# Attention block on 8 cores: variance about a pivot, halved weight loads, other x steps, and warm-up products of bf16 zeros

## The chip, the cores and the metric

One Trainium2 chip, all 8 cores. Each core works on two of the 16 images and needs nothing from the others. The metric is device time in microseconds of the slowest core, from the program's start to its end.

## The reference

```python
# x: (16, 256, 32, 32); groups of 32 channels; 8 heads of 32 channels; N = 1024 positions
mean = xg.mean(axis=(2, 3, 4)); var = xg.var(axis=(2, 3, 4))
xn = (xg - mean) * rsqrt(var + 1e-5) * scale + bias
q = wq @ xn + bq;  k = wk @ xn + bk;  v = wv @ xn + bv          # per image, 256x256 weights
attn = softmax(einsum('bhcn,bhcm->bhnm', q, k) / sqrt(32))
out = einsum('bhnm,bhcm->bhcn', attn, v)
return x + (wo @ out + bo)
```

## The kernel before

A core holds its two images in `xs` as two channel blocks (t = 0, 1) of 128 partitions by 1024 positions. "Halves" h are 512 positions; the four pairs (h, t) are `CHUNKS`, here called the quarters of x, counted (0,0), (0,1), (1,0), (1,1). Every product that has to be accurate is made of three fp32r products: a value is rounded (`xh`, `wh`, `part_h`) and its rest kept (`xl`, `wl`, `part_l`), and high x high, low x high and high x low are added up in PSUM. For x, ScalarE rounds a quarter (`round_x`, L493), and VectorE scales it again (`scale_x`, L611) and subtracts (`split_x`, L620).

Group norm is `statistics` (bn_stats per quarter, L585), `aggregate` (L591), the job "mean" (a product with `group_mean`, L970), the deviation from it and its square plus the variance (L742, L746), the job "var" (a product, L973), its drain (L751), a power on GpSimd (L422) and the `gains` (L596 to L601), which give gain and offset of x.

The attention of one image is 32 steps, numbered s; over both images T = 32 b + s. A step, or tile, is 128 keys for four heads and 512 queries. Per tile TensorE makes two pairs of scores (L995), ScalarE takes two exponentials of 128x1024 (L554) into `probs`, a ring of five, TensorE multiplies them with v (L1008), and the tiles of eight steps (a section) are added up for the softmax's denominators: the first two of a section by GpSimd (`acc_g`, L448, at the section's second step), the rest by VectorE (`add`, L767), the last ones by TensorE. The job "sums" (L901) multiplies the sum with ones; its drain is the `inverse` (L685 to L690) and `normalize_output` (L699 to L703) on VectorE.

Between the tiles, jobs are done by the hand-written lists `PROLOGUE`, `FIRST_JOBS` and `SECOND_JOBS`: entries (step, bank, job). q and k jobs (L935) are six products of 512 columns each and have a rounding on ScalarE (L467) and a `part_l` on VectorE (L721); v jobs (L836) are twelve products of 256 columns; "norm" and "bound" find out how large the scores can get, and `decide` (L640 to L662) sets the bound that the exponentials subtract. `row_maxima` is a branch on that decision on TensorE, VectorE and SyncE; with these inputs the else side is taken. All engines work through their programs in order. VectorE's order at step s is: drains of the jobs of step s-1, late adds, branch, statistics and gains of the next image, quarters of x whose step is s-1, the add of tile T-1. The second image's x is scaled and split in the first image's steps 12, 14, 17 and 18 (`X_STEPS` plus one), and ScalarE rounds it in 11, 13, 16 and 17.

SyncE issues nearly all transfers: first two quarters of x, then the four weights, whole, into the ring's last buffer, then head constants and the second image. TensorE starts with warm-up products of `group_mean` (fp32, 128 columns), which compute nothing that is used: four behind the first quarter of x, three behind the last, some around the jobs "mean" and "var".

## Time and profile before

| | us |
|---|---|
| median of 3 runs | 221.31 (221.26 to 221.32) |
| the profiled execution | 221.29 |
| its span, slowest core (7) | 219.5 |
| spans of all cores | 216.7 to 219.5 |
| TensorE, VectorE, ScalarE, GpSimd busy | 206.3, 170.3, 165.5, 58.2 |

The span runs from a core's first to its last instruction; what lies around it is in the run's time alone. Busy time is summed over the whole span.

### The profile page before, as it was taken

What the parts mean: (1) busy time and instruction counts of PE and PEld (TensorE: products, weight loads), DVE (VectorE), ACT (ScalarE), POOL (GpSimd) and SP (SyncE); (2) the same over time, 40 slices, a digit from 0 to 9 for tenths busy, and PEclk for the clock granted to TensorE, in tenths of its full rate; (3) what the DMA queues carried; (4) which work ended last, traced back from release to release, by engine and by line L of the source; (5) the groups of instructions that cost most, each with busy time, mean ns of one, the idle gap of its engine ahead of it and who ended that gap; (6) DMA issues with size and microseconds to landing.
All of it is one profiled execution on the core that took longest, in us unless ns stands there. A gap on an engine that the chain in (4) does not pass through costs nothing.

```text
span 219.5 us, 3350 instructions; the slowest of 8 cores (216.7 to 219.5 us)
## 1 busy us (share of the span) xinstructions
PE 206.3 (94%) x1234; PEld 108.7 (50%) x1234; DVE 170.3 (78%) x217; ACT 165.5 (75%) x182; POOL 58.2 (27%) x30
## 2 busy tenths in 40 slices
PE   2799999999998999989999999999999999999991
PEld 2577866555323535546655455554554334345340
DVE  2586554898799999993999399988997599298662
ACT  2256596999899779986888879995779599676700
POOL 8517744130800080005200260008000800440000
PEclk9999999999999999999999999999999999999999
DMA  7924550333400032323000043330020200000022
GB/s 140 342 97 174 213 191 3 143 145 136 153 1 0 3 143 96 145 83 113 0 4 0 0 148 143 145 143 3 0 99 35 61 3 1 0 0 3 32 63 96
DMA packets 10260, 18.12 MB, mean 83 GB/s; under 512 B 1280, under 2 KB 2304, under 8 KB 10240
## 3 DMA queue, kind: packets, MB, share of 16 engines
q1 hardware_dynamic: 9808, 17.33, 22.6%
q10 hardware_dynamic: 432, 0.53, 0.7%
q8 instruction: 12, 0.20, 0.4%
q14 instruction: 8, 0.07, 0.1%
HBM read 3.18 MB, written 2.10 MB: 24 GB/s over the span
## 4 chain that ended last, share of the span: by engine, by line
PE 48%; DVE 7%; ACT 5%; issue 5%; DVEq 0%; ACTq 0%
PE st L995 17%; PE po L1008 15%; PE pj L836 6%; ACT probs L554 5%; PE pj L901 3%; PE pj L935 3%; DVE acc_v L767 2%; DVE xl L620 1%; PE po L901 1%; PE pj L1067 1%; DVE scaled L611 1%; DVE part_l L721 1%; DVE scratch L685 1%; DVE xs L708 0%; PE pj L995 0%
## 5 line engine op out<-in xcount | busy, mean ns | idle before, releaser
L554 ACT ACTIVATE probs<-st,neg_bound 128x1024 f32<-128x1024 f32 x124 | 131.8, 1117 | 27.1 <-PE st L995 24.2
L767 DVE TENSOR_TENSOR acc_v<-acc_v,probs 128x2048 f32<-128x2048 f32 x34 | 77.8, 2288 | 2.9 <-ACT probs L554 1.1
L995 PE MATMUL st<-qs,ks 128*128 128x512 f32 x244 | 75.6, 422 | 1.6 <-ACT probs L554 1.3
L448 POOL TENSOR_TENSOR acc_g<-probs 128x1024 f32<-128x1024 f32 x16 | 38.3, 2417 | 118.3 <-ACT probs L554 118.3
L1008 PE MATMUL po<-probs,v 128*32 128x512 f32 x512 | 63.4, 600 | 0.0
L995 PEld LDWEIGHTS st<-qs,ks 128*128 128x128 f32 x244 | 40.2, 188 | 41.5 <-ACT probs L554 30.5
L1008 PEld LDWEIGHTS po<-probs,v 128*32 128x32 f32 x512 | 12.5, 108 | 29.0 <-issue 27.5
L767 DVE TENSOR_TENSOR acc_v<-acc_g,probs 128x2048 f32<-128x2048 f32 x8 | 18.3, 2284 | 2.9 <-POOL acc_g L448 2.9
L721 DVE SCALAR_TENSOR_TENSOR part_l<-pj,vec,part_h 128x512 fp32r<-128x512 f32 x12 | 9.0, 746 | 7.3 <-ACT part_h L467 7.3
L685 DVE STREAM_TRANSPOSE scratch<-pj 128x512 f32<-128x512 f32 x7 | 5.0, 713 | 11.5 <-PE pj L901 11.5
L1016 PE MATMUL st<-group_mean 128*128 128x128 f32 x26 | 7.6, 455 | 5.7 <-DMA xs<-x 5.4
L585 DVE BATCH_NORM_STATS2 bn<-xs 128x6 f32<-128x512 f32 x8 | 5.0, 682 | 6.2 <-DMA xs<-x 4.8
L1016 PEld LDWEIGHTS st<-group_mean 128*128 128x128 f32 x26 | 6.1, 326 | 6.4 <-issue 4.2
L493 ACT ACTIVATE xh<-xs,gn 128x512 fp32r<-128x512 f32 x8 | 6.2, 815 | 3.6 <-DVE gn L601 3.6
L467 ACT ACTIVATE part_h<-pj,vec 128x512 fp32r<-128x512 f32 x12 | 8.3, 689 | 0.8 <-PE pj L935 0.8
L417 POOL MEMSET ks<- 128x4096 f32 x2 | 7.0, 3514 | 5.2 <-DVE xl L620 5.2
L483 ACT ACTIVATE squares<-part_h 128x512 bf16<-128x512 f32 x13 | 8.4, 646 | 0.0
L620 DVE TENSOR_TENSOR xl<-scaled,xh 128x512 fp32r<-128x512 f32 x8 | 7.6, 961 | 0.1
L708 DVE SCALAR_TENSOR_TENSOR xs<-pj,out_bias,xs 128x512 f32<-128x512 f32 x8 | 5.8, 745 | 2.1 <-PE pj L836 1.3
L901 PE MATMUL pj<-acc_v,ones 128*32 128x512 f32 x56 | 7.4, 599 | 0.0
L417 POOL MEMSET qs<- 128x4096 f32 x2 | 7.0, 3516 | 0.1
L506 ACT ACTIVATE v<-pj 128x512 f32<-128x512 f32 x8 | 4.8, 602 | 2.5 <-PE pj L836 2.5
(147 smaller groups left out, 208.5 us busy)
## 6 DMA issues: line engine op xcount, KB each, us to landing
qs<-part_h SPq DMA_DIRECT2D x16, 256.0 KB, 2.5
ks<-part_h SPq DMA_DIRECT2D x12, 256.0 KB, 2.5
qs<-part_l SPq DMA_DIRECT2D x8, 256.0 KB, 2.5
ks<-part_l SPq DMA_DIRECT2D x6, 256.0 KB, 2.5
out<-xs SPq DMA_DIRECT2D x3, 512.0 KB, 4.3
xs<-x SPq DMA_DIRECT2D x1, 1024.0 KB, 7.5
ks<-oh SPq DMA_DIRECT2D x4, 256.0 KB, 2.5
xs<-x SPq DMA_DIRECT2D x2, 256.0 KB, 4.6
```

The source lines that it names most:

```text
L417: nc.gpsimd.memset(rows[:, g, :, :].bitcast(F32), value).then_inc(rows_set, 1)
L448: nc.gpsimd.tensor_tensor(acc_g[:, hs, :], probs[:, (T - 1) % RING, hs, :], probs[:, T % RING, hs, :], ALU.add).then_inc(added_g, 1)
L483: nc.scalar.activation(squares[:, n % 2, :], high[:, HALF * h:HALF * h + HALF].bitcast(F32), ACT.Square).then_inc(squared, 1)
L554: nc.scalar.activation(probs[:, T % RING, 2 * h:2 * h + 2, :], score_pairs[pair_of_scores(2 * T + h)], ACT.Exp, bias=neg_bound[:, g:g + 1] ...
L620: nc.vector.tensor_tensor(xl[:, t, hs], scaled[:, i % 2, :], xh[:, t, hs].bitcast(F32), ALU.subtract).then_inc(x_split, 1)
L721: nc.vector.scalar_tensor_tensor(out=low[:, hs], in0=bank[:, :], scalar=vec[:, BQ + int(kind == "k"), g:g + 1], in1=high[:, hs].bitcast(F3 ...
L767: nc.vector.tensor_tensor(acc_v[:, :, :], before[:, :, :], probs[:, T % RING, :, :], ALU.add).then_inc(added_v, 1)
L836: ins = nc.tensor.matmul(bank, lhs(a, t), rhs(c, t), start=i == 0, stop=i == len(terms) - 1)
L901: ins = nc.tensor.matmul(bank[D * j:D * j + D, :], ones[:, :], tile[:, j, :], start=start, stop=stop)
L995: ins = nc.tensor.matmul(score_pairs[pair_of_scores(k)][:, j, :], ks[:, g, 2 * e + j, P * m:P * m + P], qs[:, g, 2 * e + j, HALF * h:HALF ...
L1008: ins = nc.tensor.matmul(po[S % 2][D * j:D * j + D, :], v[:, T // STEPS % 2, m, P * g + D * j:P * g + D * j + D], probs[:, T % RING, j, :] ...
L1016: nc.tensor.matmul(st[0][:, 0, 0:P], group_mean[:, :], group_mean[:, :], start=True, stop=True)
```

## The change

- The pivot: the mean job takes the first halves' means (`bn[:, :, 0, 1]`), needs three of four statistics, and its result is a pivot and no longer the mean. The variance job makes up for it with four products in place of one (mean deviation, spread, eps, minus the mean deviation); its drain and the gains are rearranged so that x's first block can be started by its own offset.
- wq and wk are loaded, rounded and split in halves of 128 columns, the second halves behind wv.
- The third value job ("v", 2) is done in the prologue, ahead of the branch; the job "bias" goes to step 1 in its place.
- x's first two quarters are scaled and split by VectorE at step 16 instead of 12 and 14; the third and fourth stay at 17 and 18. The job sums(2) goes from step 18 to 17, so its drain goes from 19 to 18, ahead of the fourth quarter. Tile 18 is no longer added late.
- The products of the first q and k are interleaved.
- Warm-up products are of bf16 zeros with 256 columns: 14 behind the first quarter of x, then 4, 9, 3 and 5.
- At the end, the output block t = 0 is finished before the last products of t = 1.

```diff
-    (6, ("bias",)),
+    (6, ("v", 2, 1)),
 ]
...
-    (1, 6, ("v", 2, 0)), (2, 7, ("v", 3, 0)), (3, 6, ("q", 0, 1, 0)),
+    (1, 7, ("bias",)), (2, 7, ("v", 3, 0)), (3, 6, ("q", 0, 1, 0)),
...
-    (17, 6, ("q", 0, 0, 1)), (18, 7, ("sums", 2)), (19, 6, ("k", 1, 0, 1)), (20, 7, ("norm", "q", 0, 0, 1)),
+    (17, 6, ("q", 0, 0, 1)), (17, 7, ("sums", 2)), (19, 6, ("k", 1, 0, 1)), (20, 7, ("norm", "q", 0, 0, 1)),
...
-LATE_TILES = (18,)
+LATE_TILES = ()
...
+X_SPLIT_STEPS = (16, 16, 17, 18)
+WEIGHTS = [("q", 0), ("k", 0), "v", ("q", 1), ("k", 1)]
...
-            for n, w in (("q", wqT), ("k", wkT), ("v", wvT), ("o", woT)):
-                sp.dma_start(raw[n], w.rearrange("(t p) o -> p t o", p=P)).then_inc(w_loaded[n], 16)
+            for n, w, g in (("q", wqT, 0), ("k", wkT, 0), ("v", wvT, None), ("q", wqT, 1), ("k", wkT, 1), ("o", woT, None)):
+                columns = slice(0, C) if g is None else slice(P * g, P * g + P)
+                sp.dma_start(raw[n][:, :, columns], w.rearrange("(t p) o -> p t o", p=P)[:, :, columns])\
+                    .then_inc(w_loaded[n if g is None else (n, g)], 16)
...
+                for t in range(CT):
+                    nc.vector.scalar_tensor_tensor(out=gn[:, OFFSET, t:t + 1], in0=gn[:, TMP, t:t + 1],
+                                                   scalar=gn[:, RSTD, t:t + 1], in1=vec[:, GN_BIAS, t:t + 1],
+                                                   op0=ALU.mult, op1=ALU.add).then_inc(offset_ready, 1)
+                    if t == 0:
+                        nc.vector.tensor_tensor(gn[:, GAIN, :], gn[:, RSTD, :], vec[:, GN_SCALE, :], ALU.mult)\
+                            .then_inc(gain_ready, 1)
...
-                    nc.vector.tensor_scalar(gn[:, VAR, :], bank[:, 0:CT], EPS, None, ALU.add).then_inc(job_drained, 1)
+                    for t in range(CT):
+                        nc.vector.tensor_scalar(gn[:, VAR, t:t + 1], bank[:, t:t + 1], bank[:, 2 * CT + t:2 * CT + t + 1],
+                                                bank[:, CT + t:CT + t + 1], ALU.mult, ALU.add).then_inc(var_ready, 1)
...
-                        if s - 1 in X_STEPS:
-                            scale_x(bd.b + 1, X_STEPS.index(s - 1))
-                            split_x(bd.b + 1, X_STEPS.index(s - 1))
+                        for i in range(len(CHUNKS)):
+                            if s == X_SPLIT_STEPS[i]:
+                                scale_x(bd.b + 1, i)
+                                split_x(bd.b + 1, i)
...
+                for i in range(2):
+                    product(i, 0, 0, 0)
+                    product(i, 1, 0, 0)
+                product(0, 0, 0, 1)
+                product(0, 1, 0, 1)
+                product(0, 0, 1, 0)
+                product(1, 0, 0, 1)
+                product(0, 0, 1, 1).then_inc(job_filled, 1)
+                product(1, 1, 0, 1)
+                product(1, 0, 1, 0)
+                product(1, 0, 1, 1).then_inc(job_filled, 1)
...
-                    pe.wait_ge(gn_link, 1 + (CT + 3) * (bd.b + 1) + CT)
-                    ins = nc.tensor.matmul(bank[:, 0:CT], group_mean[:, :], mv[:, :, 0], start=True, stop=True)
+                    pe.wait_ge(stats_link, len(CHUNKS) * (bd.b + 2) - 1)
+                    ins = nc.tensor.matmul(bank[:, 0:CT], group_mean[:, :], bn[:, :, 0, 1], start=True, stop=True)
...
-                    ins = nc.tensor.matmul(bank[:, 0:CT], group_mean[:, :], gn[:, SPREAD, :], start=True, stop=True)
+                    nc.tensor.matmul(bank[:, 0:CT], group_mean[:, :], gn[:, DEV, :], start=True, stop=True)
+                    nc.tensor.matmul(bank[:, CT:2 * CT], group_mean[:, :], gn[:, SPREAD, :], start=True, stop=False)
+                    nc.tensor.matmul(bank[:, CT:2 * CT], group_mean[:, :], eps[:, :], start=False, stop=True)
+                    ins = nc.tensor.matmul(bank[:, 2 * CT:3 * CT], minus_group_mean[:, :], gn[:, DEV, :],
+                                           start=True, stop=True)
...
-                    nc.tensor.matmul(st[0][:, 0, 0:P], group_mean[:, :], group_mean[:, :], start=True, stop=True)
-
+                    nc.tensor.matmul(st[0][:, 0, 0:HALF // 2], squares[:, 0, 0:P], squares[:, 0, 0:HALF // 2],
+                                     start=True, stop=True)
+            pe.wait_ge(zeros_set, 1)
+            pe.wait_ge(x_first[0][0], 16)
+            warm_up(14)
             pe.wait_ge(constants, 1 + P // D)
-            pe.wait_ge(x_first[0][0], 16)
-            warm_up(4)
-            pe.wait_ge(x_first[CT - 1][NH - 1], 16)
-            warm_up(3)
...
                 if job == ("mean",):
-                    warm_up(1)
+                    warm_up(4)
                 elif job == ("var",):
-                    warm_up(2)
+                    warm_up(9)
                     pe.wait_ge(rstd_ready, 1)
-                    warm_up(1)
+                    warm_up(3)
                     pe.wait_ge(offset_ready, 1)
-                    warm_up(2)
+                    warm_up(5)
...
             for t in range(CT):
                 out_terms(pj[t][:, :], t, 1, hs, SPLIT_TERMS[:2])
-            pe.wait_ge(o_split, ALL_SECTIONS)
-            for t in range(CT):
+                pe.wait_ge(o_split, ALL_SECTIONS)
                 out_terms(pj[t][:, :], t, 1, hs, SPLIT_TERMS[2:]).then_inc(job_filled, 1)
```

## Rows read from the trace of the kernel before

**Rows 1.** The cores: span and mean granted TensorE clock.
```profile
core 0: 216.7 us, clock 1.000
core 7: 219.5 us, clock 1.000
```
**Rows 2.** Busy time by stretch, core 7, with its columns.
```profile
core 7: us, PE busy (x) PEld busy (x) DVE busy (x) ACT busy (x) POOL busy (x), PEclk, DMA share, GB/s
60.00:80.00 20.00, 18.91 (x116) 7.65 (x112) 19.48 (x24) 18.71 (x21) 3.54 (x2) 1.00 0.01 4
```
**Rows 3.** Timeline of core 0, ScalarE: exponentials of tiles 0 and 16.
```profile
start us, us, engine line op out<-in xcount [idle before <-releaser]
25.52 2.12 ACT L554 ACTIVATE probs<-st,neg_bound 128x1024 f32<-128x1024 f32 x2 [1.20 <-SPq L368]
...
70.64 2.12 ACT L554 ACTIVATE probs<-st,neg_bound 128x1024 f32<-128x1024 f32 x2 [1.17 <-issue]
```
**Rows 4.** Timeline of core 7, the start up to x's rounding.
```profile
7.17 1.88 DVE L585 BATCH_NORM_STATS2 bn<-xs 128x6 f32<-128x512 f32 x3 [2.38 <-DMA xs<-x]
...
9.41 0.50 PEld L970 LDWEIGHTS pj<-mv,group_mean 128*128 128x128 f32 x2 [0.66 <-DVE mv L591]
...
10.04 0.16 DVE L742 TENSOR_TENSOR gn<-mv,pj 128x2 f32<-128x2 f32 x1 [0.68 <-PE pj L970]
...
11.26 0.16 DVE L751 TENSOR_SCALAR gn<-pj 128x2 f32<-128x2 f32 x1
...
13.28 2.93 ACT L493 ACTIVATE xh<-xs,gn 128x512 fp32r<-128x512 f32 x4 [3.63 <-DVE gn L601]
```
**Rows 5.** Timeline of core 7: two pairs of products, the first exponential.
```profile
17.16 1.05 PE L935 MATMUL st<-xh,wkh 128*128 128x512 f32 x2
...
19.76 0.63 PE L935 MATMUL po<-xh,wkl 128*128 128x512 f32 x2
...
27.21 2.12 ACT L554 ACTIVATE probs<-st,neg_bound 128x1024 f32<-128x1024 f32 x2 [1.20 <-SPq L368]
```
**Rows 6.** Timeline of core 1: the mean product's weights, a later pair.
```profile
10.25 0.30 PEld L970 LDWEIGHTS pj<-mv,group_mean 128*128 128x128 f32 x2 [0.45 <-DVE mv L591]
...
17.92 1.05 PE L935 MATMUL st<-xh,wkh 128*128 128x512 f32 x2
```
**Rows 7.** Timeline of core 7: scores of tile 1, exponentials of tile 10.
```profile
29.38 0.73 PE L995 MATMUL st<-qs,ks 128*128 128x512 f32 x2 [0.27 <-ACT probs L554]
...
56.86 2.12 ACT L554 ACTIVATE probs<-st,neg_bound 128x1024 f32<-128x1024 f32 x2 [0.81 <-PE st L995]
```
**Rows 8.** Timeline of core 7, 69 to 95 us, around the x steps.
```profile
69.04 0.22 DVE L640 TENSOR_REDUCE head_largest<-pj 128x8 f32<-128x64 f32 x1
...
71.55 1.17 PE L995 MATMUL st<-qs,ks 128*128 128x512 f32 x4 [0.73 <-ACT probs L554]
72.33 2.12 ACT L554 ACTIVATE probs<-st,neg_bound 128x1024 f32<-128x1024 f32 x2 [1.17 <-issue]
...
75.97 0.54 DVE L611 TENSOR_SCALAR scaled<-xs,gn 128x512 f32<-128x512 f32 x1
...
76.46 5.19 POOL L448 TENSOR_TENSOR acc_g<-probs 128x1024 f32<-128x1024 f32 x2 [17.18 <-ACT probs L554]
...
76.55 2.86 DVE L620 TENSOR_TENSOR xl<-scaled,xh 128x512 fp32r<-128x512 f32 x1
...
79.99 1.95 DVE L611 TENSOR_SCALAR scaled<-xs,gn 128x512 f32<-128x512 f32 x1
...
81.97 0.69 DVE L620 TENSOR_TENSOR xl<-scaled,xh 128x512 fp32r<-128x512 f32 x1
...
82.58 0.71 DVE L685 STREAM_TRANSPOSE scratch<-pj 128x512 f32<-128x512 f32 x1
82.71 0.62 PE L935 MATMUL pj<-xh,wkh 128*128 128x512 f32 x2
...
85.55 0.69 DVE L703 TENSOR_TENSOR ol<-scratch,oh 128x512 fp32r<-128x512 f32 x1
...
94.61 0.73 PE L935 MATMUL pj<-xh,wqh 128*128 128x512 f32 x2 [0.69 <-DVE part_l L721]
```
**Rows 9.** Timeline of core 7: the last residuals.
```profile
214.64 1.41 DVE L708 SCALAR_TENSOR_TENSOR xs<-pj,out_bias,xs 128x512 f32<-128x512 f32 x2 [0.79 <-PE pj L1067]
```

More of the change, by code:

```diff
@@ L215, in values_until @@
 def values_until(bd, step):
-    return 2 + sum(j[0] == "v" for i in range(bd.b) for _, _, j in JOBS[i]) + \
+    return 3 + sum(j[0] == "v" for i in range(bd.b) for _, _, j in JOBS[i]) + \
         sum(j[0] == "v" for s, _, j in bd.jobs if s <= step)
@@ L430, in _ @@
             shift_rows_of(0)
-            rstd(Before.drained(("var",)))
+            rstd(0)
             pool.wait_ge(x_split, len(CHUNKS))
@@ L450, in _ @@
                     if s == RSTD_STEP and not bd.last:
-                        rstd(bd.drained(("var",)))
+                        rstd(bd.b + 1)
         @block.scalar
@@ L527, in _ @@
             round_part(Before, *firsts[3])
+            for piece in WEIGHTS[3:]:
+                round_weight(piece)
             copy_values(Before, ("v", 0, 1), Before.number(("v", 0, 1)) - 1)
@@ L774, in _ @@
                 drain(Before, job, Before.number(job) - 1)
-                if job == ("mean",):
-                    split_weight("q")
-                elif job == ("var",):
-                    split_weight("k")
-                    dve.wait_ge(vec_loaded, 16)
+                if job == ("var",):
+                    for piece in WEIGHTS[:2]:
+                        split_weight(piece)
                     gains(0)
@@ L789, in _ @@
                     split_weight("v")
+            for piece in WEIGHTS[3:]:
+                split_weight(piece)
             row_maxima(0)
@@ L837, in three, with first_products, product @@
                 return ins
+            def first_products(p):
+                parts_of = [(kind, wh[kind], wl[kind], banks[BANK[p + i]]) for i, kind in enumerate("qk")]
+                for i in range(len(parts_of)):
+                    bank_free(p + i)
+                done = {}
+                def product(i, a, c, t):
+                    kind, high, low, bank = parts_of[i]
+                    if a == 0 and c == 0:
+                        pe.wait_ge(weights_rounded, WEIGHTS.index((kind, 0)) + 1)
+                        pe.wait_ge(x_rounded, t + 1)
+                    elif a == 1:
+                        pe.wait_ge(weights_split, WEIGHTS.index((kind, 0)) + 1)
+                    else:
+                        pe.wait_ge(x_split, t + 1)
+                    done[i] = done.get(i, 0) + 1
+                    return nc.tensor.matmul(bank[:, :], (high, low)[a][:, t, 0:P], (xh, xl)[c][:, t, 0:HALF],
+                                            start=done[i] == 1, stop=done[i] == len(SPLIT_TERMS) * CT)
+                for i in range(2):
[9 more added lines that the diff above has]
+                product(1, 0, 1, 1).then_inc(job_filled, 1)
             def first_scores(e):
@@ L889, in row_maxima @@
                     if G == 0:
-                        for e in range(2):
-                            value_tile(pj[1], 1, e)
+                        for i in range(1, 3):
+                            for e in range(2):
+                                value_tile(pj[i % 2], i, e)
                         for e in range(2):
```

88 lines of the change are left out of this document (54 added, 34 removed).

## Prediction

> **What bounds the kernel now.** I read the cores' spans first [rows 1]: 216.7 us on core 0, 219.5 on core 7, the profiled one, and the execution took 221.29 us, so 1.8 us lie around the span. The median of the runs is 221.31, so the sum is made against 221.3 without a correction. The windows come next [rows 2]: between 60 and 80 us VectorE is busy 19.48 of 20 us and TensorE 18.91. TensorE is the busiest engine over the span, but here VectorE is the full one, and this is where the x steps are edited. Two places matter: the chain up to the first exponential, and this stretch. What happens between them and behind them was compared across cores: core 0's first exponential starts 1.69 us ahead of core 7's (25.52 against 27.21), and its tile 16's does too (70.64 against 72.33) [rows 3, 5, 8], so what the start gains is carried on whole.
>
> In the start [rows 4] the statistics of the last three quarters of x run from 7.17 to 9.05 us, the mean product begins at 9.41 behind the aggregation, the deviation starts at 10.04, the variance's drain at 11.26, and the first rounding of x at 13.28. Each is released by the one before. Behind that come the products of q and k [rows 5]. A pair of 512-column products takes 1.05 us at 17.16 and 0.63 at 19.76, the starts of successive products 0.43 and 0.235 us apart. That is 1.2 and 2.4 columns per ns: TensorE runs the first nine or ten of twelve products at the lower of its two levels although its mean granted clock is printed as 1.000 [rows 1]. The first exponential starts at 27.21, that is 13.93 us after x's first rounding.
>
> **The start, part by part.** (1) The pivot. The mean product now uses the first half's means and needs only three statistics, so it is done when the aggregation is; the deviation starts where the mean product does now, about 9.40, instead of at 10.04, 0.64 us gained. (2) The variance job grows from one small fp32 product to four, so six more passes. A pass's weight load takes 0.25 us at the low level (two in 0.50 [rows 4]) and 0.15 at the high one (two in 0.30 on core 1 [rows 6]): 0.9 to 1.5 us more. (3) Its drain has two operations ahead of GpSimd instead of one, and the gains need two instead of three; at 0.19 us apart they cancel. The weight splits leave the space between mean and variance, but are done during GpSimd's power, which they fill about exactly; if they stick out it costs 0.1. Together x is first rounded 0.25 us later at the high level, 0.85 at the low one.
>
> (4) The warm-up products and the new order of q's and k's. If the level is high when the products start, nine or ten of them save 0.2 us each, 1.9 us. The interleaved order lets k follow q within 0.7 us, and ScalarE (x's four roundings 2.93 us, then wv) is free by then. So the sum of this part lies between -2.1 and -1.7 with the high level. On the cores that rose early (0 and 4) less is left, but they don't set the end. If the level is low, five products of 256 columns (0.21 us each, half of the 0.43) behind the offset reach past the first rounding by 0.3 to 0.6 us, and nothing is gained: +0.5 with (2). Core 1 in the same profile shows both outcomes: after fourteen uninterrupted fp32 warm-ups its mean product loads in 0.30 instead of 0.50 [rows 6], yet at 17.92 its pairs took 1.05 again. A level once reached can be lost before it is used. I take the start at -1.5 us: the high level on most cores, with 0.25 paid in (2) and the slowest core a little worse than the profiled one.
>
> (5) Halved weights: a rounding and a split of half the columns are half as long; two more of each are done late, on ScalarE and VectorE before the second tile, where both have waits (ScalarE is released for the first tile only by the branch). Two more loads delay the other image's x by one us on SP's queue, needed 15 us later. At nothing; the bound is 0.3 us if ScalarE's copy of the first values is late. (6) The third value job moves ahead of the branch and the bias job into step 1. TensorE's sum is unchanged, and the 0.27 us for which it waits between the scores of tile 1 [rows 7] are filled: -0.27. (7) The second image's variance job in step 4 has the same six passes more, in a stretch where TensorE sets the pace (the exponential of tile 10 waits 0.81 us for it [rows 7]): 6 x 0.13 = +0.8. (8) At the end the output of tile t=0 is finished before t=1's products. Both residuals start behind all products, 1.41 us for two from 214.64 [rows 9]; now the first has two of t=1's products less ahead of it (2 x 0.235), and the second follows 0.7 behind it: -0.3.
>
> **The x steps.** Now VectorE scales and splits x's first two quarters at steps 12 and 14, 1.2 us each, ahead of adds; afterwards both at 16. So the bound's decision, 69.04 now [rows 8], comes 1.19 earlier, at 67.85. TensorE restarts 2.51 us behind it (71.55), so it could at 70.36, but it is busy until about 70.75. Gain 0.8: the scores of tile 16 at 70.75, its exponential at 71.5, tile 17's at 74.5, and GpSimd's first addition, which follows tile 17's first half, at 75.66 instead of 76.46.
>
> VectorE meanwhile: between decision and third quarter stand now two adds and quarter two; afterwards two adds and quarters one and two, 1.19 more, behind a decision 1.19 earlier. So the third quarter's scaling comes up at 75.97, as now. And here is the price. The rows show what a meeting with GpSimd's addition costs: the split that starts at 76.55, 0.09 us after the addition, takes 2.86 us instead of 0.69, and the scaling at 79.99 takes 1.95 instead of 0.54; it ends 0.28 us after GpSimd does [rows 8]. Transposes and operations that read PSUM are not held up. Of the third quarter one operation escapes today; with the addition waiting since 75.66 both meet it: scaling to 78.7, GpSimd's second addition then takes its turn to 81.2, split to 81.8.
>
> The fourth quarter suffers more from the order than from this. Sums(2) is moved to step 17 and drained at 18 ahead of the fourth quarter. Its inverse and normalisation take 3.66 us (82.58 to 86.24 [rows 8]). Queued: part_l to 82.5, sums to 86.2, quarter four to 87.4. TensorE reaches k of step 19 at 82.2 (82.71 now, -0.8 for tile 16, +0.3 because q waits for quarter two) and its sixth product at 83.4, needs that quarter, and waits 3.9 us; behind it stand the scores of tile 20, and behind those ScalarE. Today the quarter is ready at 82.66 and the job starts at 82.71. Tiles 20 onward: -0.8 + 0.3 + 3.9 - 0.7 (the wait at 94.61 [rows 8], gone because VectorE is less in arrears) = +2.7; I take +2.6.
>
> The Trainium skill (SBUF — State Buffer, "SBUF: two separate sides") says that VectorE and GpSimd share a port pair and that whoever starts first holds it for the whole instruction. The measured 2.86 and 1.95 us agree. By that rule the third quarter would be held twice, as in the sum.
>
> **Sum.** 221.3 - 1.5 - 0.27 + 0.8 - 0.3 + 2.6 = 222.6 us.
>
> **Rivals.** A, the forecast: the third quarter meets both additions, level high at the start: 222.6, its own range 221.9 to 223.6; chance 0.42.
> B: the third quarter meets only one. It does if its scaling starts ahead of GpSimd's addition, which decides at 0.3 us of tile 17, or if the split slips in between the two additions. Then it is done at 79.4, the fourth at 84.95, TensorE waits 1.5, and tiles behind come 0.4 later: 220.4. For it: the 0.09 us by which today's race is lost; against it: GpSimd waits from 75.66. 0.28, from 219.6 to 221.4, so mostly faster.
> C, the other side: no addition in the way, because VectorE keeps the port over its back-to-back operations, or tile 17 is late enough. The third is ready at 77.2, the fourth at 83.7, the wait is 0.3, and the 0.7 at 94.61 is saved as well: -1.1 in place of +2.6, 218.9. For it: VectorE is left 3.6 us less held than today, and its adds are all done when the quarters start. Against: 2.86 and 1.95 on every core. It decides for faster as soon as the wait of step 19 is under 1.5 us. 0.24.
> D: A with a level still low when q's products start, so the warm-ups don't do what they are there for: -1.5 becomes +0.5, 224.6. 0.06.
>
> **Numbers.** Range 218.8 to 223.9: it reaches from C to A's upper side, adding 0.3 for the level on single cores; outside stay D and the tails of C and A. About 0.2% (0.44 us) is what a measurement of this kernel tells from no change. Slower: A and D, 0.48 and a bit of B, 0.50. Faster: C 0.22, B 0.20, 0.42. Same: what is left of B and C, 0.08.
>
> **What would show it.** Right: pairs of L935-like products 0.47 us apart from the first; the deviation starting at once behind the aggregation; four small products in the variance job; ScalarE's tile 16 without its 1.17 us gap; a scaling and a split of the second image's third quarter over 2 us each, a split of the fourth behind L703, and TensorE idle 4 us between the scores of tiles 19 and 20. Wrong: all four splits at 0.69 us with the fourth quarter done before TensorE needs it; products 0.43 apart at the start; or a TensorE that falls back to the low level behind the 4 us wait, which would add up to 1.5 us.

## The result, and the profile after

The changed kernel is slower by more than the forecast's range: 228.04 us in the median of four runs against 221.28, ratio 1.0236 (95% 1.0152 to 1.0319). Timed once more in the last experiment it took 227.73 against 221.7, ratio 1.0275 (1.0246 to 1.0304). Ratios here leave out disturbed executions, medians don't, so where the two differ the ratio decides. The first profiled execution took 226.08 us, with spans of 218.8 to 224.3 us.

Cores differ in when their x arrives: the aggregation of the statistics starts anywhere from 7.8 to 10.6 us over these profiles, whatever the kernel. So I cut each core's time at events and average each stretch over eight cores: from the aggregation to x's first rounding (X), to the first exponential of a tile (T0, T1, ...), to the end.

| stretch, us, mean of 8 cores | before | changed | changed, again | forecast of the difference |
|---|---|---|---|---|
| aggregation to X | 4.17 | 4.28 | 4.52 | +0.25 (0.85 at the low level) |
| X to T0 | 13.46 | 12.36 | 12.37 | about -1.75, so that the start is -1.5 |
| T0 to T1 | 2.48 | 3.85 | 4.28 | -0.27 |
| T4 to T5 (variance job) | 3.15 | 3.82 | 3.82 | +0.8 |
| T15 to T16 | 3.30 | 2.53 | 2.53 | -0.8 |
| T17 to T19 | 7.17 | 7.63 | 7.63 | +0.3 |
| T19 to T20 | 2.58 | 6.08 | 6.09 | +3.9 |
| T20 to T21 | 2.94 | 4.01 | 4.71 | none |
| T21 to T24 | 9.01 | 8.10 | 8.10 | -0.7 |
| T63 to the end | 12.04 | 11.80 | 12.34 | -0.3 |
| aggregation to the end | 209.28 | 213.59 | 215.51 | +1.3 |

Stretches that are not listed changed by 0.15 us or less. The last one scatters by itself: 11.6 to 12.6 us over the cores of the kernel before.

**The x steps.** First VectorE and GpSimd in core 7's timeline, 67 to 88 us (start, duration, engine, line, operation; in brackets the idle time in front and its releaser). They answer to [rows 8].

```profile
67.84 0.22 DVE L667 TENSOR_REDUCE head_largest<-pj 128x8 f32<-128x64 f32 x1
...
75.36 0.69 DVE L646 TENSOR_TENSOR xl<-scaled,xh 128x512 fp32r<-128x512 f32 x1
75.97 2.61 DVE L637 TENSOR_SCALAR scaled<-xs,gn 128x512 f32<-128x512 f32 x1
78.61 2.76 DVE L646 TENSOR_TENSOR xl<-scaled,xh 128x512 fp32r<-128x512 f32 x1
81.30 0.74 DVE L748 SCALAR_TENSOR_TENSOR part_l<-pj,vec,part_h 128x512 fp32r<-128x512 f32 x1
81.96 0.70 DVE L712 STREAM_TRANSPOSE scratch<-pj 128x512 f32<-128x512 f32 x1
...
85.52 0.54 DVE L637 TENSOR_SCALAR scaled<-xs,gn 128x512 f32<-128x512 f32 x1
86.10 0.69 DVE L646 TENSOR_TENSOR xl<-scaled,xh 128x512 fp32r<-128x512 f32 x1
```
```profile
75.75 5.08 POOL L464 TENSOR_TENSOR acc_g<-probs 128x1024 f32<-128x1024 f32 x2 [16.47 <-ACT probs L574]
```

The third quarter is scaled 6.90 us behind tile 15 (69.07), where the forecast has 6.93, and 0.22 us behind the start of GpSimd's addition. Scaling and split take 2.61 and 2.76 us instead of 0.54 and 0.69. That the 75.97 agrees to the hundredth is luck: by the forecast's own terms all of this should have stood 0.97 us earlier, for what start and variance job were to give (-1.5 - 0.27 + 0.8). Behind scaling and split come part_l, the drain of sums(2), and only then the fourth quarter, ready at 86.8. TensorE in the same stretch:

```profile
82.40 0.62 PE L1006 MATMUL pj<-xh,wkh 128*128 128x512 f32 x2
...
83.33 0.40 PE L1006 MATMUL pj<-xl,wkh 128*128 128x512 f32 x1
86.84 0.50 PE L1006 MATMUL pj<-xl,wkh 128*128 128x512 f32 x1 [3.11 <-DVE xl L646]
87.19 1.09 PE L1071 MATMUL st<-qs,ks 128*128 128x512 f32 x4
88.21 3.56 PE L1084 MATMUL po<-probs,v 128*32 128x512 f32 x16
```

The sixth product waits 3.11 us for that split. Then comes what the sum left out: sixteen products with v take 3.56 us at 88.21, and 1.92 at 79.52 ahead of the wait. That is the low one of the two levels, 1.2 instead of 2.4 GHz. ScalarE waits for both:

```profile
71.61 2.12 ACT L574 ACTIVATE probs<-st,neg_bound 128x1024 f32<-128x1024 f32 x2 [0.42 <-issue]
...
87.47 0.69 ACT L483 ACTIVATE part_h<-pj,vec 128x512 fp32r<-128x512 f32 x1 [3.20 <-PE pj L1006]
88.05 2.12 ACT L574 ACTIVATE probs<-st,neg_bound 128x1024 f32<-128x1024 f32 x2
...
92.53 2.13 ACT L574 ACTIVATE probs<-st,neg_bound 128x1024 f32<-128x1024 f32 x2 [1.84 <-PE st L1071]
```

Tile 16 has lost most of its gap (0.42 where [rows 8] have 1.17). Tile 20 comes 5.91 us behind tile 19 instead of 2.58, and tile 21 4.47 behind tile 20 instead of 2.94. The fall isn't certain: in the first profile cores 1 and 5 kept 1.000 and have 2.8 us from T20 to T21, core 7 has 4.5. When the kernel was run again all eight fell, 4.4 to 5.2 us each. Core 4 of that profile, by windows:

```profile
core 4: us, PE busy (x) PEld busy (x) DVE busy (x) ACT busy (x) POOL busy (x), PEclk, DMA share, GB/s
80.00:90.00 10.00, 6.89 (x44) 3.32 (x37) 9.76 (x12) 5.24 (x6) 3.41 (x2) 1.00 0.22 81
90.00:100.00 10.00, 10.00 (x59) 4.28 (x58) 9.01 (x7) 8.10 (x10) 0.00 (x0) 0.83 0.31 116
100.00:110.00 10.00, 10.00 (x67) 5.73 (x68) 4.38 (x6) 8.18 (x10) 2.64 (x2) 1.00 0.33 122
```

TensorE is busy 6.89 of 10 us in the stretch with the wait and granted 0.83 in the next.

**The start.** Core 7 of the first profile, answering to [rows 4, 5]:

```profile
6.78 3.07 PE L1092 MATMUL st<-squares 128*128 128x256 bf16 x14 [6.78 <-DMA xs<-x]
...
9.19 0.28 DVE L615 BATCH_NORM_AGGREGATE mv<-bn 128x2 f32<-128x12 f32 x2
...
9.69 0.28 PE L1041 MATMUL pj<-bn,group_mean 128*128 128x2 f32 x2
...
10.01 0.16 DVE L770 TENSOR_TENSOR gn<-mv,pj 128x2 f32<-128x2 f32 x1 [0.53 <-PE pj L1041]
...
10.60 0.38 PE L1045 MATMUL pj<-gn,group_mean 128*128 128x2 f32 x2 [0.17 <-DVE gn L774]
...
11.29 0.36 PE L1048 MATMUL pj<-gn,minus_group_mean 128*128 128x2 f32 x2
...
13.40 2.94 ACT L510 ACTIVATE xh<-xs,gn 128x512 fp32r<-128x512 f32 x4 [3.42 <-DVE gn L626]
...
14.90 0.39 PE L894 MATMUL st<-xh,wkh 128*128 128x512 f32 x1
...
15.13 0.40 PE L894 MATMUL st<-xh,wkl 128*128 128x512 f32 x1
...
22.82 0.41 PE L1037 MATMUL pj<-by_head,ones 128*128 128x64 f32 x2
...
24.53 1.16 PE L911 MATMUL st<-qs,ks 128*128 128x512 f32 x4 [1.31 <-issue]
...
25.35 2.12 ACT L574 ACTIVATE probs<-st,neg_bound 128x1024 f32<-128x1024 f32 x2 [1.27 <-PE st L911]
```

The pivot was to free the deviation from waiting, yet it still waits, 0.53 us for the mean product. The 14 warm-up products stand in front of that product in TensorE's program, begin only when x's first quarter lands, and last until 0.7 us behind the start of the aggregation. So here the mean product starts 0.50 us behind that start (0.34 in the kernel before) and the deviation 0.82 (0.96). It is the same on cores 1, 2 and 4 of this profile and on four cores of the second. Only on the other four, where x's first quarter comes earlier against the rest, does the mean product start 0.48 us ahead of the aggregation and the deviation 0.39 behind it.

The products of q and k start 0.23 us apart from the first, so the level is high and the bound's product comes 9.42 us behind X. But now the first scores (L911) stand idle for 1.31 us. What they wait for is named on a core where that record is complete (core 4, the same profile):

```profile
24.40 1.17 PE L911 MATMUL st<-qs,ks 128*128 128x512 f32 x4 [1.28 <-DMA ks<-ol]
```

It is the landing of k's low part in `ks`. Everything up to the bound became faster, that chain (drain, issue on SyncE, transfer) did not. In the mean of eight cores and counted from X, the bound's product comes at 9.68 us instead of 11.11. The transfer of k's low part is issued at 8.01, where it was 8.08, and has landed at 11.43, where it was 10.70: before, the landing was hidden behind the bound, now it is last. From issue to landing it takes 3.42 us instead of 2.62. In every kernel with the changed start the mean is 3.28 to 3.66, also with the old warm-ups (3.28), with the value job moved back (3.41) and without the pivot (3.66); with the old start it is 2.62 to 2.64. Which edit lengthens it is not shown; of the start's edits the halved weights and the interleaved order were never undone. In TensorE's program the next value jobs stand behind the scores, so nothing fills the wait. The profile of the changed kernel run again (the last experiment) shows the worst of it, on core 4:

```profile
25.59 1.60 PE L911 MATMUL st<-qs,ks 128*128 128x512 f32 x4 [1.23 <-issue]
...
26.99 0.63 PE L874 MATMUL pj<-wvh,xh 128*128 128x256 f32 x2
...
29.54 0.40 PE L874 MATMUL pj<-wvh,xh 128*128 128x256 f32 x2
```

Pairs of 256 columns take 0.63 us at 26.99 and 0.40 at 29.54: the low level again, T1 5.16 us behind T0.

### The profile page after: what moved, and what is told of

It reads as the page before. It is cut to its first block, busy times and chain, and to the rows that moved or that the text cites. A ratio compares the mean times of both kernels' runs of the same rounds, so it can differ in the third digit from the quotient of the medians.

```text
span 224.3 us, 3422 instructions; the slowest of 8 cores (218.8 to 224.3 us)
## 1 busy us (share of the span) xinstructions
PE 208.0 (93%) x1255; PEld 108.1 (48%) x1255; DVE 175.4 (78%) x228; ACT 165.8 (74%) x184; POOL 55.7 (25%) x30
## 4 chain that ended last, share of the span: by engine, by line
PE 71%; DVE 8%; ACT 8%; issue 6%; DMA 5%; SPq 1%; DVEq 0%; ACTq 0%
PE st L1071 23%; PE po L1084 21%; PE pj L874 8%; ACT probs L574 7%; PE pj L1006 6%; PE pj L972 4%; DVE acc_v L804 3%; PE st L1092 3%; DMA xs<-x 3%; DMA qs<-part_l 2%; DVE scaled L637 2%; PE po L972 1%; PE pj L1146 1%; PE st L894 1%; DVE xs L735 1%
## 5 line engine op out<-in xcount | busy, mean ns | idle before, releaser
L1084 PE MATMUL po<-probs,v 128*32 128x512 f32 x512 | 65.0, 613 | 0.0
L1092 PE MATMUL st<-squares 128*128 128x256 bf16 x35 | 7.5, 400 | 6.6 <-DMA xs<-x 6.6
L1092 PEld LDWEIGHTS st<-squares 128*128 128x128 bf16 x35 | 5.0, 150 | 8.3 <-issue 6.6
L1006 PE MATMUL pj<-xl,wkh 128*128 128x512 f32 x12 | 4.0, 404 | 3.1 <-DVE xl L646 3.1
L874 PE MATMUL pj<-wvh,xh 128*128 128x256 f32 x32 | 6.7, 290 | 0.0
```

The lines of the kernel that those rows point to most:

```text
L874: ins = nc.tensor.matmul(bank, lhs(a, t), rhs(c, t), start=i == 0, stop=i == len(terms) - 1)
L1006: ins = nc.tensor.matmul(bank[:, :], w[a][:, t, P * g:P * g + P], (xh, xl)[c][:, t, HALF * h:HALF * h + HALF], start=i == 0 and t == 0, st ...
L1084: ins = nc.tensor.matmul(po[S % 2][D * j:D * j + D, :], v[:, T // STEPS % 2, m, P * g + D * j:P * g + D * j + D], probs[:, T % RING, j, :] ...
L1092: nc.tensor.matmul(st[0][:, 0, 0:HALF // 2], squares[:, 0, 0:P], squares[:, 0, 0:HALF // 2], start=True, stop=True)
```

## The experiments

**One: the x steps back.** The changed kernel with the old steps for x and sums(2).

```diff
-X_SPLIT_STEPS = (16, 16, 17, 18)
+X_SPLIT_STEPS = (12, 14, 17, 18)
-LATE_TILES = ()
+LATE_TILES = (18,)
-    (17, 6, ("q", 0, 0, 1)), (17, 7, ("sums", 2)), ...
+    (17, 6, ("q", 0, 0, 1)), (18, 7, ("sums", 2)), ...
```

> The changed kernel with the x steps of the kernel before (12, 14, 17, 18, sums(2) at 18, tile 18 late); all else changed. Theory (the x steps cost the time, by the wait at step 19 and the low clock behind it): tile 19 to tile 20 falls from 5.9 to 2.6 us and tile 20 to 21 from 4.5 to 2.9, the granted clock is 1.00 from 80 to 100 us, tile 16's exponential has its wait of 1.17 us again; about 4.5 us less than the changed kernel, 221.0 to 222. Rival (the clock is lower because of the warm-up products or the denser start, whatever the x steps): tile 20 to 21 stays over 4 us on most cores and the time stays above 223.5.

222.77 us, ratio 1.0051 (1.0030 to 1.0071). T19 to T20 is 2.58 us again, T20 to T21 2.94. T1 to the end takes 189.52 us, where the changed kernel has 193.10 and 194.34: the x steps with what follows them cost 3.6 and 4.8 us, the second with 0.55 of the last stretch in it, which scatters. What is left, 0.5% over the kernel before, lies in the rest of the change.

**Two: the x steps alone,** in the kernel before.

> The kernel before with nothing but the new x steps (16, 16, 17, 18, sums(2) at 17, tile 18 not late). Theory: tile 16 starts 0.8 us earlier behind tile 15, both operations of the third quarter take over 2 us, TensorE waits 3 us for the fourth quarter, tile 19 to 20 takes 5.9 us and 20 to 21 4.4; from tile 10 on 3.6 us more than before, less 0.0 elsewhere: 224.5 to 226. Rival (warm-ups or the start are the cause): 221 to 222, as the two waits trade places.

225.36 us, ratio 1.0166 (1.0146 to 1.0187): most of the loss, but in another place. On most cores TensorE waits in step 17 (T17 to T18 8.8 us) and no longer in 19 (2.58). Core 7, VectorE, GpSimd and TensorE:

```profile
76.73 2.87 DVE L623 TENSOR_TENSOR xl<-scaled,xh 128x512 fp32r<-128x512 f32 x1
79.53 2.58 DVE L614 TENSOR_SCALAR scaled<-xs,gn 128x512 f32<-128x512 f32 x1
```
```profile
76.71 5.12 POOL L451 TENSOR_TENSOR acc_g<-probs 128x1024 f32<-128x1024 f32 x2 [16.42 <-ACT probs L557]
```
```profile
79.66 0.50 PE L939 MATMUL pj<-xl,wqh 128*128 128x512 f32 x1 [2.55 <-DVE xl L623]
...
80.97 1.87 PE L905 MATMUL pj<-probs,ones 128*32 128x512 f32 x8
```

GpSimd started 0.02 us ahead of the second quarter's split, so the split of quarter two was held instead of that of quarter three, and q's job of step 17 waited for it; the eight products at 80.97 take 1.87 us instead of 1.04, low level again. Core 5 went the other way and has its wait in step 19 (6.3 us). From T17 to T21 that is 4.6 us more than before on core 7 and 5.6 on core 5, so there is a price whichever quarter loses the race.

**Three: the fourth quarter ahead of the drain of sums(2).**

```diff
-X_SPLIT_STEPS = (16, 16, 17, 18)
+X_SPLIT_STEPS = (16, 16, 17, 17)
```

> The changed kernel with the fourth quarter at step 17, ahead of the drain of sums(2); the port is met as before. Theory with both parts (held operations, and the drain of 3.6 us ahead of the fourth quarter): the third quarter is still split at 81.3, the fourth at 82.5, just about when TensorE needs it (82.4 to 83.3); tile 19 to 20 takes 2.6 to 3.2 us, no low clock: about 4.5 us less than the changed kernel, 221 to 222. Rival (the held operations alone cost it): the wait stays at 2 us or more and the time at 224 or more.

224.56 us, ratio 1.0092 (1.0057 to 1.0128). T19 to T20 falls from 6.08 to 3.50 and T20 to T21 to 2.83, so no core falls to the low level there; the 0.91 us of T21 to T24 are lost again (9.01). The order of the queue alone takes 2.6 of the 3.5 us away. That doesn't leave 0.9 for the two meetings: taken away alone, in experiment five, they are worth 2.7, since it takes both to make the fourth quarter so late. The 221 to 222 us that were expected were not reached, as T1 to T63 is still 1.3 us over the kernel before (0.67 of them the variance job) and the start is late.

**Four: the wait filled.** 28 bf16 products of zeros with 256 columns at the head of k's job in step 19.

```diff
+                    if bd is BODIES[0] and job == ("k", 1, 0, 1):
+                        for _ in range(28):
+                            nc.tensor.matmul(bank[:, 0:HALF // 2], fillers[:, 0:P], fillers[:, :], start=True, stop=True)
```

> The changed kernel with 28 products of bf16 zeros (256 columns) at the head of k's job of step 19, which fill the 3.1 us in which TensorE waits for the fourth quarter. The wait itself stays. Theory (the low clock comes from TensorE standing idle in that wait): tile 19 to 20 stays near 5.9 us, tile 20 to 21 falls from 4.5 to 2.9, the granted clock of 80 to 100 us is 1.00, the time 1.5 us less and its spread smaller. Rival (the clock is lowered for another cause, such as the load of all cores): 20 to 21 stays at 4.5 us.

225.59 us, ratio 1.0178 (1.0121 to 1.0235). T19 to T20 stays at 5.91, since the wait is only filled; T20 to T21 is 2.83 on all eight cores. TensorE on core 7:

```profile
84.27 3.23 PE L1002 MATMUL pj<-fillers 128*128 128x256 bf16 x28
...
90.05 1.92 PE L1089 MATMUL po<-probs,v 128*32 128x512 f32 x16
```

1.92 where the changed kernel has 3.56. So the low level comes with the idle time in front of it, and costs 1.2 us in the mean of the first profile and 1.9 in that of the second.

**Five: GpSimd later.** The same steps as in the change, but GpSimd's addition at tile 17 waits for the third quarter's split.

```diff
+                            if T == 17 and h == 0:
+                                pool.wait_ge(x_split, len(CHUNKS) + 3)
                             pool.wait_ge(exp_done, 2 * T + h + 1)
```

> The changed kernel with one wait more: GpSimd's addition of tile 17 starts when the second image's third quarter is split. Theory (held operations, then the drain of sums(2)): scaling and split of the third quarter take 0.54 and 0.69 us and end at 77.2 on a core like the profiled one, the drain of sums(2) ends near 82.5, the fourth quarter is split at 83.7, TensorE waits 0.3 us for it, tile 19 to 20 takes 2.9 us, 20 to 21 2.9: 4 to 4.5 us less than the changed kernel, 221.3 to 222.3. Rival (the order alone is the cause, the held operations are hidden): a wait of 2 us or more stays in step 19.

223.33 us, ratio 1.0069 (1.0037 to 1.0101). Both operations of the third quarter are short, GpSimd starts 0.7 us later than in the change and takes no longer, and TensorE idles 0.57 us in front of k's sixth product instead of 3.11 (0.3 was expected):

```profile
75.06 0.55 DVE L639 TENSOR_SCALAR scaled<-xs,gn 128x512 f32<-128x512 f32 x1
75.65 0.69 DVE L648 TENSOR_TENSOR xl<-scaled,xh 128x512 fp32r<-128x512 f32 x1
```
```profile
76.42 4.74 POOL L466 TENSOR_TENSOR acc_g<-probs 128x1024 f32<-128x1024 f32 x2 [18.04 <-DVE xl L648]
```

T19 to T20 is 3.37, T20 to T21 2.83, T21 to T24 8.10. T1 to the end takes 189.3 us where the change has 193.1 and the kernel before 189.2, and 0.67 of that is the variance job: without the meetings with GpSimd the x steps lose nothing.

**Six: the old warm-ups,** in the kernel of experiment one (fp32, 4 + 3 ahead of the mean job, then 1, 2, 1 and 2).

> The changed kernel with the x steps of before and the fp32 warm-up products of before; to be held against the run with the x steps back alone. Theory: TensorE is at the low level when q's products start, the first exponential starts 1.2 to 2 us later (26 to 28 us), but the second tile only 0.5 to 1 us later, because with the new warm-ups TensorE stands in front of the landing of k's low part; time 0.3 to 1 us more. Rival (the bf16 warm-ups do nothing for the end): the same time as with the x steps back.

224.13 us, ratio 1.0101 (1.0061 to 1.0141). That is 0.5% over experiment one, but the intervals overlap, so the time alone doesn't tell them apart. The stretches do: the aggregation to X takes 5.01 us instead of 4.22 and X to T0 13.10 instead of 12.03. Up to T0 the bf16 warm-ups gain 1.9 us.

**Seven: the third value job back in step 1,** in the kernel of experiment one.

> The changed kernel with the x steps of before, and the third value job back in step 1 with the bias job ahead of the branch; against the run with the x steps back alone. Theory A (TensorE does value jobs 1 and 2 one after the other between the scores of tiles 0 and 1, so the job moved there costs its own 1.4 us less the bias job's 1.0 at tile 1, given back in step 1): tile 0 to 1 falls from 3.9 to 3.4 us, tile 2 is at the same place, time within 0.3 us. Theory B (the move itself costs the 1.4 us by which tile 1 stands behind): tile 2 comes 1 us or more earlier, time 1 us less.

223.46 us, ratio 1.0108 (1.0043 to 1.0173), which its interval doesn't tell from experiment one. In the stretches the sum is 0.27 us shorter (209.50 against 209.77); T0 to T1 is 3.50 instead of 4.00 and still 1 us over the kernel before. The moved job isn't what makes tile 1 late, and it gains nothing.

**Eight: a value job ahead of the first scores,** in the kernel of experiment one.

```diff
-                elif job == ("v", 1, 1):
+                elif job == ("v", 2, 1):
                     products_of_first_step()
```

> The changed kernel with the x steps of before, and the value job 1 ahead of the first scores instead of behind; against the run with the x steps back alone. Theory (TensorE stands 1.3 us for the landing of k's low part with a value job queued behind the scores): the value job fills the wait, the first exponential is 0 to 0.4 us later, tile 1 about 1.0 us earlier, everything behind it too, no low level behind the wait: 221.3 to 222.0, that is 1 us less. Rival (the wait is not in TensorE's way, because ScalarE or the branch set tile 1): no change.

221.4 us, ratio 1.0016 (0.9997 to 1.0035). T0 to T1 is 2.48 to 2.51 us on all eight cores, as in the kernel before, and X to T1 15.18 us instead of 16.03. The job fills the wait:

```profile
24.96 0.40 PE L874 MATMUL pj<-wvh,xh 128*128 128x256 f32 x2
...
25.67 1.09 PE L911 MATMUL st<-qs,ks 128*128 128x512 f32 x4
```

**Nine: all four quarters, then GpSimd.** Experiments three, five and eight together, the wait of GpSimd now for the fourth split.

```diff
-X_SPLIT_STEPS = (16, 16, 17, 18)
+X_SPLIT_STEPS = (16, 16, 17, 17)
+                            if T == 17 and h == 0:
+                                pool.wait_ge(x_split, len(CHUNKS) + 4)
```

> The changed kernel with all four quarters of the second image's x scaled and split by VectorE ahead of GpSimd's addition: quarters three and four both at step 17, GpSimd's first addition of that section waits for the fourth split, and value job 1 is ahead of the first scores. Theory (the x steps lose only by meetings with GpSimd's addition and by the fourth quarter standing behind the drain of sums(2); the start loses only by the wait for k's low part): all splits take 0.69 us, tiles 19 to 20 and 20 to 21 are 2.6 and 2.9 us apart, tile 24 starts about 69.2 us behind tile 0 (70.4 with the old x steps, 69.8 before), and the time is 220.3 us, 0.4% under the kernel before. Rival (holding GpSimd back has a price of its own, because VectorE's next add needs GpSimd's sum): that add and the ring of five buffers hold ScalarE up by 1 us or more and the time is 221.4 or above.

220.35 us, ratio 0.9946 (0.9933 to 0.9959): the first version faster than the kernel before. T19 to T20 is 2.58, T20 to T21 2.94, T21 to T24 8.10. VectorE and GpSimd on core 7:

```profile
78.51 0.69 DVE L648 TENSOR_TENSOR xl<-scaled,xh 128x512 fp32r<-128x512 f32 x1
...
81.55 0.69 DVE L728 TENSOR_TENSOR scratch<-po,scratch 128x512 f32<-128x512 f32 x1
82.28 2.05 DVE L730 CAST oh<-scratch 128x512 fp32r<-128x512 f32 x1
```
```profile
79.28 4.76 POOL L466 TENSOR_TENSOR acc_g<-probs 128x1024 f32<-128x1024 f32 x2 [19.24 <-DVE xl L648]
```

There still is a meeting, but a harmless one. The operation at 81.55, which reads PSUM, is not held. The cast at 82.28 is, and takes 2.05 us instead of 0.43, with nothing that is urgent behind it. The Trainium skill (SBUF — State Buffer, "SBUF: two separate sides") lets the one that starts first keep the shared port pair for its instruction; the held cast, and the race of 0.02 us in experiment two, agree.

**Ten: one product less in the variance job.** In the kernel of experiment nine, deviation and spread are multiplied together.

```diff
-                    nc.tensor.matmul(bank[:, 0:CT], group_mean[:, :], gn[:, DEV, :], start=True, stop=True)
-                    nc.tensor.matmul(bank[:, CT:2 * CT], group_mean[:, :], gn[:, SPREAD, :], start=True, stop=False)
+                    nc.tensor.matmul(bank[:, 0:2 * CT], group_mean[:, :],
+                                     gn[:, DEV:SPREAD + 1, :].rearrange("p k t -> p (k t)"), start=True, stop=False)
```

> The same kernel, but the variance job multiplies deviation and spread in one product of four columns instead of two of two columns, in the start and in step 4: two passes less in each. Theory (what the variance job costs is passes of TensorE, 0.15 us each in the start and 0.13 in the body, six more than before): 0.3 us less in front of x's first rounding and tiles 4 to 5 are 3.55 us apart instead of 3.82, 0.55 us together, 219.8. Rival (the added 0.7 us of step 4 comes from the drain, whose operations stand in VectorE's way, or from the new gains, and not from TensorE): tiles 4 to 5 stay 3.8 us apart and the time is within 0.1 us of the kernel that it is compared with.

220.17 us, ratio 0.9942 (0.9923 to 0.9962), against experiment nine within the intervals. T4 to T5 is 3.59 instead of 3.82, and on the fastest cores the aggregation to X is 3.56 instead of 3.79: 0.23 us in either place for one product of two passes. The theory holds in the stretches. The time didn't show the whole of it: tile 1 came up to 0.6 us late again on some cores.

**Eleven: the repaired x steps alone,** in the kernel before.

> The kernel before with nothing changed but the x steps, and these as in the run with all four quarters: quarters one to four at 16, 16, 17, 17, sums(2) at 17, no late tile, GpSimd's addition behind the fourth split. Theory: the x steps themselves are a gain once nothing stands in the quarters' way, because the decision comes 1.2 us earlier: tile 16's wait gone (-0.8), the wait at 94.61 gone (-0.7), 220.0 us. Against the run with everything of the change it shows what start, variance job and end are worth: by the tile starts -0.4 together, so 0.3 to 0.5 us between the two. Rival (the old steps are as good as any, since TensorE is the bound behind tile 20): within 0.2% of the kernel before, 221.3.

220.92 us, ratio 0.9965 (0.9953 to 0.9977), less gained than the 220.0 that were expected. T15 to T16 and T21 to T24 give 0.77 and 0.91 us back, but T17 to T19 costs 0.83 more (8.00 against 7.17), because q of step 17 waits for the second quarter's split, which stands at 76.60 now. T1 to T63 is 0.70 us shorter than in the kernel before.

**Twelve: without the pivot.** Experiment nine with the jobs mean and var, their drains and the gains as before the change.

```diff
-                    pe.wait_ge(stats_link, len(CHUNKS) * (bd.b + 2) - 1)
-                    ins = nc.tensor.matmul(bank[:, 0:CT], group_mean[:, :], bn[:, :, 0, 1], start=True, stop=True)
+                    pe.wait_ge(gn_link, 1 + GN_LINKS * (bd.b + 1) + CT)
+                    ins = nc.tensor.matmul(bank[:, 0:CT], group_mean[:, :], mv[:, :, 0], start=True, stop=True)
...
-                    nc.tensor.matmul(bank[:, 0:CT], group_mean[:, :], gn[:, DEV, :], start=True, stop=True)
-                    nc.tensor.matmul(bank[:, CT:2 * CT], group_mean[:, :], gn[:, SPREAD, :], start=True, stop=False)
-                    nc.tensor.matmul(bank[:, CT:2 * CT], group_mean[:, :], eps[:, :], start=False, stop=True)
-                    ins = nc.tensor.matmul(bank[:, 2 * CT:3 * CT], minus_group_mean[:, :], gn[:, DEV, :],
-                                           start=True, stop=True)
+                    ins = nc.tensor.matmul(bank[:, 0:CT], group_mean[:, :], gn[:, SPREAD, :], start=True, stop=True)
```

> The kernel with all four quarters ahead of GpSimd's addition and value job 1 ahead of the first scores, but with the jobs mean and var, their drains and the gains as they were before the change (mean of the aggregated statistics, one product in the variance job); warm-ups, halved weights, order of products and end are the changed ones. Theory (the pivot loses more by its six passes than it gains by starting 0.64 us early): x's first rounding is on average no later, 0.0 to 0.3 us earlier, tiles 4 to 5 are 3.14 us apart instead of 3.82, and the time is 219.5 us, 0.7 to 0.9 under the kernel that it is compared with. Rival (the pivot is worth its passes, as its start outweighs step 4): x is first rounded 0.6 us or more later, which eats the 0.68 of step 4, and the time stays at 220.3.

219.3 us, ratio 0.9906 (0.9885 to 0.9926), the best of all. The aggregation to X takes 3.81 us instead of 4.45 and T4 to T5 3.15 instead of 3.82, so the pivot costs 0.64 us in the start and 0.67 in the body. On the fastest cores it is 3.79 against 3.52: there the level is high and the mean product early, and the pivot still loses. On the slowest it is 5.21 against 3.93, with the level low and the mean product held by the warm-ups besides. The variance job of experiment nine's core 7, where the level was low, shows the cost of the products:

```profile
10.70 0.55 PE L1047 MATMUL pj<-gn,group_mean 128*128 128x2 f32 x2
...
11.97 0.57 PE L1050 MATMUL pj<-gn,minus_group_mean 128*128 128x2 f32 x2
```

The four products start 0.42 us apart, 0.23 at the high level (10.60 to 11.29 for three on core 7 of the changed kernel). Three of them are 1.27 or 0.69 us. The earlier deviation wins 0.57 (0.39 behind the aggregation's start instead of 0.96) on the cores where the warm-ups are out of the way, and at most 0.14 on the others.

**Thirteen: the changed kernel again,** unedited.

> The changed kernel once more, nothing edited, so that the experiments can be held against more than four of its runs. If its loss is the one of the first traces, it takes 226.0 us, 2.1% over the kernel before; if the first figures were of an unlucky few, it takes 224.7 or less, as tile starts that vary by core would allow, and the experiments gain that much less on it.

227.73 us, ratio 1.0275. Its stretches are in the table above. The loss is real and rather larger than first seen. Of the 1.9 us more from the aggregation to the end 0.7 is T20 to T21, as every core fell to the low level behind the wait of step 19, 0.7 is the stretch up to T1, and 0.5 the last one.

## Why the prediction was wrong

The forecast named the wait that made the kernel slower, and placed and sized it well. It missed the time because the start gained nothing by tile 1 and because the low level behind the wait was not in the sum. From the aggregation to the end the forecast is +1.3 us, measured are +4.3 in the first profile and +6.2 in the second.

- "What the start gains is carried on whole": this is the step that failed. The comparison of cores 0 and 7 behind it held between cores of one kernel, whose stretches from X on are alike. In the changed kernel the order of arrivals is another. T0 is 1.1 us earlier in the mean behind X (2.0 on core 7), T1 0.3 to 0.7 later. The sum had -1.5 and -0.27, the stretches to T1 give +0.38 and +1.06: 2.1 to 2.8 us missed. I had asked what hides each edit, but not which transfer becomes late once the products are early. Experiment eight shows what the wait does: with it filled, the aggregation to T1 takes 19.40 us, 1.1 to 1.8 less than in the changed kernel (20.49, 21.17). But that is only 0.7 under the kernel before (20.11), not 1.77. The missing 1 us has no experiment of its own. The rows show three things: the pivot's lead is absent on half the cores, the fast cores gain little behind X (core 0 takes 12.75 us to T0 before and 12.40 in experiment eight), and on single cores the level is still low when q's products start (core 6 of experiment eight, 0.43 us apart from 14.92, and 13.91 us from X to T0).
- Its parts: (1) to (3) the pivot, forecast at +0.25 to +0.85, measured +0.11 and +0.35 in the mean, with experiment twelve's +0.64 for the pivot alone; the rest of the start's edits, warm-ups among them, give a part of that back. So the total is near, but one step under it failed: (1) has the mean product done when the aggregation is and 0.64 us gained on every core. The warm-ups of (4), in front of it, take this away on four of eight cores (0.14 gained on core 7); where they don't it is 0.57. The products of (2) cost 0.69 to 1.27 us (forecast 0.9 to 1.5). (4) Warm-ups and order: forecast between -2.1 and -1.7 at the high level; the bound's product comes 11.59 us behind X on core 7 before and 9.42 after, -2.17. So TensorE's products gave what was forecast, and experiment six confirms the warm-ups' part. The first exponential got only 1.10 us of it in the mean, because the scores then waited for k's low part. The slow cores of before gained most of it, the fast ones (12.75 us from X to T0) little, as was said.
- (5) Halved weights, at nothing: not shown. On core 7 the copy of the first values is released by TensorE with 0.23 us idle ahead of it, not late by ScalarE's two new roundings. But they were never undone alone, and they are one of the two edits left that can have lengthened the transfer of k's low part by 0.8 us.
- (6) The third value job, forecast at -0.27: experiment seven gives +0.3 or nothing.
- (7) The body's variance job, forecast at +0.8: +0.67, from T4 to T5 on every core.
- (8) The end, forecast at -0.3: the last residual begins 7.56 us behind T63 on core 7, 7.77 before. That is -0.2, and the mean of the last stretch scatters by more; this edit wasn't undone alone either.
- The x steps, forecast at +2.6: tile 16 -0.77 (forecast -0.8), q's wait and the moved sums +0.46 (+0.3), TensorE's wait in step 19 +3.5 (+3.9, less as the fourth quarter was ready at 86.8 instead of 87.4), T21 to T24 -0.91 (-0.7), T24 to T63 +0.13. The sum is +2.4. Both operations of the third quarter met an addition, rival A; rivals B and C did not happen.
- The low level behind the wait, named as what would make the prediction wrong and priced at up to 1.5 us: +1.07 and +1.77. It belonged into the sum. Where a 3.9 us wait of TensorE is forecast, its level behind it is part of the price; experiment four shows that it goes when the idle time is filled.
- Rival D, the low level at q's products, did not happen on the whole, only on single cores (core 3 of the first profile, 0.43 us apart from 15.27). Yet the low level came later, behind the wait of the first scores, on three cores of the second profile.
- Two slips in the working changed nothing: 512 columns in 0.235 us are 2.2 columns per ns and not 2.4, and rival C's terms add up to -0.9 and not -1.1.

It stays open why the level stays high behind the same wait on cores 1 and 5 of one profile and falls on all of the next, and how much of experiment ten's late tile 1 is such a fall.

## What to carry to other kernels

When a stage is made faster, list every input of the instruction that comes first behind it, transfers above all, and forecast the time at the next point at which all engines meet, here tile 1 and not tile 0. Look also at what stands in front of the instruction that is to start earlier: here the warm-ups held the product that the pivot was to advance. A wait of TensorE can have a second price behind it. Filled with zeros it loses that price alone (experiment four); filled with a job that is due anyway it is no longer lost time (experiment eight). A race between VectorE and GpSimd that is decided by hundredths of a microsecond is best settled in the program: one wait on GpSimd took T1 to the end from 193.1 or 194.3 us to 189.3, and with the fourth quarter moved up a step as well the x steps became a gain.

## What the runs showed of the hardware

- TensorE's level fell behind waits as short as 1.2 us (core 4 of the second profile, at 25.59), though not behind those of 1.27 and 1.30 us on its cores 5 and 6; behind the 3.1 us of step 19 it fell on 14 of 16 cores.
- With 14 products of zeros run one after another (3.07 us from 6.78), the level was high for the mean product on core 7 of the changed kernel and still low for the variance job on core 7 of experiment nine (0.57 at 11.97). From aggregation to X that is 3.79 to 5.21 us over cores with the same program.
- GpSimd's memset of 3.51 us seems to hold VectorE too: the sign change of `group_mean` at 1.92 takes 3.23 us and ends 0.07 behind it. No run is without that memset. It cost nothing here, as x's last two quarters arrive behind it.

```profile
1.57 3.51 POOL L433 MEMSET ks<- 128x4096 f32 x1
1.92 3.23 DVE L600 TENSOR_SCALAR minus_group_mean<-group_mean 128x128 f32<-128x128 f32 x1
```
